# Eight unread matrix products a batch ahead of TensorE's waits in a graph attention loop

### What is the reference?

```python
h = jnp.einsum('nf,fhd->nhd', x, W)              # 8 heads of 32
e = leaky_relu(a_src[src] + a_dst[dst], 0.2)     # 200000 edges, sorted by dst
e_max = segment_max(e, dst)
e_exp = jnp.exp(e - e_max[dst])
denom = segment_sum(e_exp, dst)
alpha = e_exp / (denom[dst] + 1e-16)
out = segment_sum(h[src] * alpha[:, :, None], dst).reshape(N, -1) + bias
```

### Which lines change?

Each even step of `scatter` now issues two products of 240 columns, float32, identity x a part of the projection's weights, ahead of its wait for the messages. They write the columns 272 to 511 of the step's own PSUM bank; nothing reads these columns. There are four even steps in a batch, so eight such products. The wait for the bank (`ad`) moves to the front of the step.

```diff
     CHAIN = 9
+    IDLE = 240
...
             def scatter(j, a, s):
                 b = a % RING
+                until(pe, ad, j * STEPS + (s + 1 - BANKS))
                 if s % 2 == 0:
+                    for _ in range(2):
+                        pe.matmul(po[:, s % BANKS, 512 - IDLE:512], C.ident[:, :], C.waug[:, 0, 0:IDLE], start=True, stop=True)
                     pe.wait_ge(ms, j * 4 + (s // 2 + 1))
                 if s == 0:
                     pe.wait_ge(oc, j + 1)
-                until(pe, ad, j * STEPS + (s + 1 - BANKS))
                 for t in range(SUB):
                     last = pe.matmul(po[:, s % BANKS, 0:W], o[:, b, s * SUB + t, :], g[:, b, s * SUB + t, :],
                                      start=t == 0, stop=t == SUB - 1)
```

### What does the profiler show before the change?

The page is one execution under the profiler, slowest core; times in us unless marked ns, Lnnn a source line. Parts: engine busy times, 40 slices in busy tenths (PEclk is TensorE's granted clock), DMA queues, the critical chain, the costliest instruction groups (busy, mean ns, idle before and its releaser), DMA issues. The chain is left out here.

```text
span 5434.2 us, 87122 instructions
## 1 busy us (share of the span) xinstructions
PE 4154.5 (76%) x27330; PEld 3005.7 (55%) x27331; DVE 3456.4 (64%) x7261; ACT 1654.4 (30%) x2854; POOL 2239.6 (41%) x2208
## 2 busy tenths in 40 slices
PE   3477777777777777746999841999999999769992
PEld 2355555555555555534888731666656666458872
DVE  6466666666666666697555468888888888641115
ACT  1233333333333333221222253333333333131121
POOL 1477777777777777601666513000000000202220
PEclk9677777787778777756999975999999999859996
DMA  4766666666666666552566523444444444323333
GB/s 122 186 168 169 169 169 163 168 169 169 163 167 170 169 163 167 133 216 70 192 200 200 177 88 90 90 86 87 80 84 88 80 92 81 88 89 106 112 117 102
DMA packets 946862, 733.78 MB, mean 135 GB/s; under 512 B 703102, under 2 KB 832054, under 8 KB 944599
## 3 DMA queue, kind: packets, MB, share of 16 engines
q1 hardware_dynamic: 835851, 433.62, 30.9%
q0 software_dynamic: 104144, 289.95, 20.0%
q10 hardware_dynamic: 6652, 7.32, 0.4%
HBM read 483.39 MB, written 92.34 MB: 106 GB/s over the span
## 5 line engine op out<-in xcount | busy, mean ns | idle before, releaser
L1286 POOL DMA_INDIRECT gat_rows<-h_rows,gat_sources x1664 | 1582.3, 951 | 509.6 <-issue 486.5
L1524 PE MATMUL gat_sum_ps<-gat_rows,gat_onehot 128*128 128x265 f32 x3328 | 1168.6, 510 | 5.5 <-DVE gat_rows L1416 5.3
L1524 PEld LDWEIGHTS gat_sum_ps<-gat_rows,gat_onehot 128*128 128x128 f32 x3328 | 793.3, 250 | 193.5 <-issue 6.6
L1921 ACT CAST gnn_z<-build_ps 128x392 bf16<-128x392 f32 x992 | 474.5, 487 | 848.1 <-PE build_ps L1936 842.6
L1863 DVE TENSOR_TENSOR onehot_low<-dense_codes,dense_iota_bf 128x2048 bf16<-128x2048 bf16 x496 | 603.7, 1217 | 2.6 <-PE build_ps L1936 2.6
L1842 POOL DMA_INDIRECT front_rows<-zf_piece_rows,vrow_nodes x62 | 64.2, 1035 | 1230.6 <-PE front_ps L1968 1220.4
L1946 PE MATMUL back_ps<-zb_pieces,gnn_z 128*128 128x384 bf16 x3038 | 565.6, 326 | 0.0
L1968 PE MATMUL front_ps<-x_res_wide,front_rows 128*128 128x448 bf16 x2604 | 562.6, 353 | 0.0
L1936 PEld LDWEIGHTS build_ps<-onehot_high,onehot_low 128*128 128x128 bf16 x7936 | 339.7, 98 | 307.5 <-issue 141.4
L1416 DVE TENSOR_TENSOR gat_rows<-gat_rows,gat_numerators_ps 128x1024 f32<-128x1024 f32 x416 | 502.0, 1207 | 0.0
L1936 PE MATMUL build_ps<-onehot_high,onehot_low 128*128 128x49 bf16 x7936 | 363.8, 188 | 167.9 <-DVE onehot_high L1863 143.8
(11 more groups left out here) (366 smaller groups left out, 5281.9 us busy)
## 6 DMA issues: line engine op xcount, KB each, us to landing
moe_w<-in_L_ffn_W SPq DMA_DIRECT2D x112, 512.0 KB, 4.1
gat_targets<-gat_step_targets SPq DMA_DIRECT2D x104, 512.0 KB
moe_w<-in_L_ffn_w SPq DMA_DIRECT2D x32, 1024.0 KB
gat_rows<-h_rows,gat_sources POOLq DMA_INDIRECT x1664
moe_taken<-moe_rows_out SPq DMA_DIRECT2D x21, 896.0 KB, 11.1
moe_rows_out<-moe_slot_zeros SPq DMA_DIRECT2D x36, 512.0 KB
gat_flags<-gat_tile_flags SPq DMA_DIRECT2D x104, 128.0 KB
normal_rows<-moe_xn_all SPq DMA_DIRECT2D x14, 896.0 KB
```

Source lines behind the costliest of these rows:

```text
L1286: pool.indirect_dma_start(out=g[:, b, t, :], out_offset=None, in_=T.h[:, :], in_offset=bass.IndirectOffsetOnAxis(ap=idx[:, b, t:t + 1], ax ...
L1524: last = pe.matmul(po[:, s % BANKS, 0:W], o[:, b, s * SUB + t, :], g[:, b, s * SUB + t, :], start=t == 0, stop=t == SUB - 1)
L1921: nc.scalar.copy(AT[:, k % 2, :, CHUNK * c:CHUNK * (c + 1)], pb[:, c % 2, 0:CHUNK * NT].rearrange("p (u h) -> p h u", u=CHUNK)).then_inc(a ...
```

### How long did it take before?

| | before |
|---|---|
| time, median of 3 runs | 5426.85 us (5425.95 to 5428.24) |
| the profiled execution's own time | 5436.09 us |
| its span in the trace | 5434.2 us |
| mean granted TensorE clock | 0.844 |
| TensorE products busy (whole span) | 4154.5 us, 76% |
| TensorE weight loads busy | 3005.7 us, 55% |
| VectorE busy | 3456.4 us, 64% |
| ScalarE busy | 1654.4 us, 30% |
| GpSimd busy | 2239.6 us, 41% |

### Did it help?

Run time stayed within half a per cent, up by 0.28%.

| | before | after |
|---|---|---|
| time, median | 5426.94 us (5424.17 to 5430.90, 12 runs) | 5442.78 us (5437.23 to 5444.78, 12 runs) |
| ratio to before | | 1.0028, 95% interval 1.0019 to 1.0037 |
| profiled execution's own time | 5436.09 us | 5442.12 us |
| span in the trace | 5434.2 us | 5440.3 us |
| mean granted TensorE clock | 0.844 | 0.871 |

The account below looks back on a forecast made before the run. The prediction took GpSimd's gather issues to bound the attention loop; its terms summed to 0 +- 3 us, and a few microseconds over 5426.85 as margin for late releases gave 5429 us, range 5418 to 5475 us.

Parts of the forecast that it names:

- GpSimd bounds the loop; a faster TensorE wins nothing: Attention loop, about 200 to 2330 us: GpSimd's 1664 gather issues take 2092 us; only 20.4 us idle put down to TensorE.
- The clock stays higher, as the products fill the waits: TensorE's waits of 1.99 and 1.85 us a batch: products shorten them, keeping more of the granted clock at 1.00, not 0.50.
- One place is close: the sums free a buffer 0.05 us before GpSimd's next issue: After rows land: scatter ends at 1629.69 us, issue at 1629.74; at full clock 3.0 us replaces 3.8, GpSimd still not waiting.
- The strongest rival of the prediction: Buffer release after landing: half clock delays it 1.7 us, 0.8 us a period, 83 us in all, 5510 us; no separate chance.
- 0 +- 3 us over 104 batches: Whole attention loop, drain included: the summed effect of the added products on the time.
- The drain: End of the attention loop: included in the sum of 0 +- 3 us, with no size of its own.
- Within 0.2%: Whole kernel: the outcome that the time stays within 0.2%, chance 0.63, beside 0.13 faster and 0.24 slower.

### Why was the prediction only partly right?

The main cause of the measured loss (5442.78 us where it was 5426.94, 0.28%): the added products moved VectorE's operations to where they hold GpSimd's gather issues. Issues over 1.0 us went from 44 to 95 of 1664, and the gathers, which set the pace of the loop, took 2094.7 us where they took 2088.2. With one input of three VectorE operations (the second scan of the maxima, the leaky relu, the difference behind it) moved from SBUF to PSUM, and every product kept, no issue over 1.0 us was left and the kernel took 5431.05 us beside 5432.09 us of the kernel before, a ratio of 1.0000 in place of 1.0028. The kernel before with the same edit took 5428.97 us, so that the products then cost 2.1 us, which is within the noise.

- **"GpSimd bounds the loop; a faster TensorE wins nothing" was right.** GpSimd's gaps stay at 0.3 us and sum to 509.6 us before and after, though each instruction of TensorE's 265-column products went from 510 to 460 ns and the granted clock from 600 to 1200 us rose from 0.79 to 0.85.
- **"The clock stays higher, as the products fill the waits" was right in direction.** But it did not become full: four 265-column products took 3.58 us at 1612 us and 1.96 us at 1631 us.
- **"One place is close: the sums free a buffer 0.05 us before GpSimd's next issue" was a misreading.** The issue that begins at 1629.74 us is the sixth of its batch, and waits for no buffer; the profile had merely named the last event before it. The batch whose buffer is freed there starts some 14 us later. One can see it from the landing: the copy of a batch's rows begins 1.9 us after the end of its last issue, so the copy at 1625.15 us belongs to the issue that began at 1622.23 us, and the next batch began at 1623.48 us. Over all batches the slack between the last sum from a buffer and its refill is 13.8 us or more before and 12.4 us or more after. The strongest rival of the prediction, a release that comes 1.6 us too late at half clock and costs 83 us, could therefore not happen, and the prediction names nothing else that would lead to the upper end of its range, 5475 us.
- **The step that failed is the sum, "0 +- 3 us over 104 batches".** It counted only what GpSimd waits for between issues and took the 0.95 us of an issue as fixed. The page before already showed a mean of 951 ns, and the trace issues of up to 1.13 us, all during VectorE operations with two SBUF inputs. GpSimd waited for no semaphore and was still slowed inside its instructions. That term measured +6.4 us in the traces (5.9 us held before, 12.3 after).
- **The drain was put within the same 3 us.** There TensorE is on the path: with the two added products (four instructions, 0.97 us) in front of each pair of steps, VectorE's additions waited 5.2 us for the sums instead of 2.9, and the drain took 37.8 us in place of 35.5. Without the products in the last turns it took 33.1 us. This is the smaller term.
- **The centre, 5429 us, was 14 us low; 5442.78 us lies in the range of 5418 to 5475.** "Within 0.2%" had been given 0.63; it came out slower by 0.28%, for a reason that the prediction did not have. That the time still lies in the range is luck: 15.8 us of loss are far outside the 3 us of its sum, and the only loss larger than that which it names is the late release, which does not exist.

The two terms make 6.4 + 2.3 = 8.7 us in the traces, and the medians differ by 15.8 us (10 to 20 by the interval). What fills the rest is not settled. A trace is one execution, and that of the kernel before was a long one. The kernel before with only the wait for the bank moved, traced at 5425.1 us and so near the median, has 5.0 us of held issues, and its gathers take 2084.1 us: against it the gathers of the kernel after are 10.7 us longer, 7.3 us of it in held issues, and the drain about 2.5 us longer. But the traces also vary by themselves. The loop without its held issues took between 2078.8 and 2084.3 us in the eight traces, with and without the products, and the stages behind the attention loop, whose code no run changes, took between 3106.7 and 3116.7 us. What is shown is the cause, by both directions of it: moving VectorE by 0.4 us with no product added costs 13.0 us (ratio 1.0021), and moving it by 0.6 us with all products there takes the ratio from 1.0028 to 1.0006.

The Trainium skill, page "SBUF — State Buffer", section "Who interferes with whom", states that a VectorE instruction with two SBUF inputs contends with a GpSimd instruction that reads SBUF, and that one with at most one SBUF input, outside the modes that use two ports, does not. The traces agree on both halves: 44 scans with both inputs in SBUF and a mean issue of 1.024 us, 38 with one of them in PSUM and 0.945 us. The same page of the Trainium skill, section "SBUF: two separate sides", has it that whichever starts first has the ports for its whole instruction, and the other is blocked. The traces agree that each can hold the other: a scan that began 0.10 us or more before an issue lengthened it, to an end 0.75 to 0.76 us after the scan's own; one that began less than 0.10 us before it took up to 544 ns itself in the kernel before, in place of 482. They do not agree that the issue has the ports for all of its 0.95 us: those lengthened scans end 0.46 us after the issue's start, and in the kernel before an issue was not lengthened by a scan that ended less than 0.2 us after its start.

### What carries over to other kernels?

Where GpSimd issues gathers back to back and sets the pace, look at the spread of its issue durations, not only at its waits: here VectorE operations with two SBUF inputs that began just before an issue lengthened it by up to 0.18 us, and putting one input in PSUM took that away. Work added to an engine with plenty of slack was not free in this loop, since it moved another engine against the regular row of issues; a loss of 0.2 to 0.3% came from that alone, and it is told from a real cost by moving the same instructions without the change. A releaser that the profile names at an ordinary gap (0.3 us here) is no evidence of a tight place: find which batch the instruction belongs to first.

### What did the runs show of the hardware?

- An indirect gather issue of 128 rows takes 0.947 us, with 0.30 us to the next. A VectorE scan with two SBUF inputs (0.48 us) that began 0.10 to 0.27 us before it lengthened it by up to 0.20 us: in the eight traces together, to 1.14 us from 0.10 us before it and to 1.00 to 1.03 us from 0.21 to 0.24 us. A sum or difference of 0.29 us did so when it began 0.05 to 0.14 us before it, and the leaky relu (0.43 us) once by 0.22 us.
- The reverse was seen in four of the traces: 53 scans with two SBUF inputs that began 0.03 to 0.10 us before an issue took up to 0.55 us and ended 0.45 to 0.46 us after its start, while the issue took its usual time. The same scan with one of the inputs in PSUM took 479 to 482 ns at every distance.
- A VectorE multiplication by a constant, 256 columns from SBUF to PSUM, stood in the place where issues are held some 20 times in the kernel after with one input from PSUM and left the issue at 0.946 us.
- Eight products that fill TensorE's waits lifted the mean granted clock from 600 to 1200 us from 0.79 to 0.85 and did not keep it at 1.00: the scatter of four products behind the landed rows took 3.58 us at 1612 us and 1.96 us in the next batch, at 1631 us.
